# Attention weights loaded after all index tiles, first ternary loads held back, norm columns on VectorE instead of GpSimd, 17 instead of 19 products of zeros

## The chip, the cores and the metric

The kernel runs on the 8 cores of one Trainium2 chip, each core on its own two sequences out of 16. The metric is the device time in microseconds (us) of the slowest core. All cores run the same program, load their own slice of x and the same weights.

## What is computed

A two-layer transformer-like stack over x of shape (16, 256, 256), float32; every step is x = x + step(layernorm(x)):

```
x = x + gated recurrence(layernorm(x))   # two 16x16 block-diagonal gates, tanh/exp, h = a*h + x over 256 tokens
x = x + ffn_lut(layernorm(x))            # silu(n @ G.T) * (n @ U.T) @ Dn.T, weights = lut[idx], 688 inner columns, 16 table entries
x = x + attention(layernorm(x))          # attention across the 256 channels: softmax(q.T k) over channels, then Wo
x = x + ffn_ternary(layernorm(x))        # silu(gate) * up, rms norm, projection; weights quantized to 3 values in groups of 64
```

The weights of the second step aren't stored: they are int32 indices into a table of 16 values. Those of the fourth are float32 and are quantized in the kernel.

## The kernel before, in words

Each core holds its 512 tokens as 4 tiles of 128 tokens, two to a sequence (b = 0, 1). The five engines each have a program written out by hand as a list of calls (L392 to L432 for GpSimd, L540 to L691 for ScalarE, L914 to L1150 for VectorE, L1325 on for TensorE), and they meet only in semaphores. An engine takes its calls strictly in order, so that a call that waits holds up everything behind it.

What the change touches, and what the prediction speaks of:

- **Loads (SyncE, L295 to L315).** `load_idx(l)` (L280) fetches index tile l, of 9; there are four buffers, so from l = 4 on it waits until `powers(l - 4, ...)` has read the old one. `load_x(b)` (L277) fetches a sequence, `load_attention(n)` (L287) one of the four attention matrices, 256 KB each. These matrices are first used by `qk_product(0)`, in the second half of the kernel.
- **Ternary loads (GpSimd, `load_ternary(q)`, L321).** Six pieces of float32 weights, cast to bf16 on the way. Piece 1 is issued near the start, piece 0 after index tile 3 has landed; the others wait for a free buffer.
- **The weight lookup.** `powers(l, h)` (L794) turns the indices of tile l into small powers of two, in two halves; it waits for the tile. `masks(l)` (L804) turns them into bytes that are one or zero. Both are VectorE. `lookup(l, e)` on TensorE (L1190) multiplies the masks by a table, 12 products for each e of 0 to 3; `lookup(l, 0)` waits for `masks(l)`, and for `lookup_low(l - 2)` (VectorE, L813), which with `lookup_high` (ScalarE, L457) empties the PSUM bank.
- **Layer norms, k = 1 to 4, per sequence b.** VectorE makes statistics (`ln_stats`, `ln_mean`, `ln_var`), GpSimd the inverse root by a power (`ln_pow`, L375), and the odd token tile needs one more column of 128 numbers, minus mean times inverse root (`ln_shift`, L380, GpSimd, one `tensor_scalar` of one element per partition). `ln_norm_even` (VectorE, L783) normalizes the even tile, `ln_norm_odd` (ScalarE, L446) the odd one, and `ln_turn(k, t)` (TensorE, L1167) transposes tile t. After that `ln_copy` (ScalarE) and, for k = 2 and 4, `ln_low` (VectorE, L790) prepare the operand of the next products. In TensorE's list `ln_turn(1, 2)` stands between `lookup(2, 1)` and `lookup(2, 2)`.
- **Start of TensorE.** `warm_up(19)` (L1184, called at L1325) multiplies a tile of zeros 19 times, then the lookups begin.
- **First recurrence.** `ternary_abs(0)` (ScalarE, L491) is followed on TensorE by `ternary_sum(0, 0)` and `turn_back(0)`.
- **Attention.** `p_norm` (VectorE, L894) scales the softmax rows that `weighted(0)` waits for.
- **Last layer.** GpSimd adds up squares (`t_sum_up`, L384); VectorE has `t_mult` (L897) and `t_low` (L901).

The loop that a call belongs to can be read from its arguments; these lines show what the change moves on GpSimd:

```
def ln_shift(k, b):                      # GpSimd before, VectorE after
    t = b * ST + 1
    g.tensor_scalar(nr[k][:, t:t + 1], mv[k][:, t, 0:1], rs[k][:, t:t + 1], -1.0, ALU.mult, ALU.mult)...
def load_ternary(q):
    if q == 0:
        pool.wait_ge(idx_in[3], 16)
```

## Time and profile before

| | us |
|---|---|
| median of 3 runs | 126.19 (126.13 to 126.42) |
| the profiled execution, its own time | 126.54 |
| its span on the slowest core (core 7), first to last instruction | 125.0 |
| spans of the 8 cores | 124.0 to 125.0 |
| TensorE busy on core 7 | 116.2 (93% of the span) |
| VectorE, ScalarE, GpSimd busy | 100.9, 81.6, 36.3 |

The profile is taken on every core; what follows is core 7's if no other is named. Times in it are microseconds from that core's first instruction. What a run reports lies 1.5 us above the span of its slowest core. The names in a row are the program's tiles: `power` and `mask` are those of the lookup, `xn` the normalized tokens, `ln_ve`, `ln_rs` and `ln_nr` the columns of a layer norm, `q_b` and `q_a` ternary weights, `th_lo` the output of `t_low`.

### The profile page before, as it was taken

To read this page: it belongs to the slowest core of one execution; us is meant where nothing else is said; L and a number is where in the kernel's file an instruction comes from. 1 tells how busy PE (TensorE), PEld (TensorE's weight loads), DVE (VectorE), ACT (ScalarE), POOL (GpSimd) and SP (SyncE) were. 2 spreads that over 40 slices of the span, in tenths; PEclk is the share of its full clock that TensorE was granted. 3 is DMA by queue.
4 is the path that set the end of the run, shared out by engine and by line. 5 is a ranking of instruction groups with operands and counts; after the bars stand their busy time and mean duration, and the time that the engine had idled before them with its cause. 6 is when DMAs were issued, how large, how long until landed. Compare 5 with 4: busy or idle time off the path is not lost.

```text
span 125.0 us, 2755 instructions; the slowest of 8 cores (124.0 to 125.0 us)
## 1 busy us (share of the span) xinstructions
PE 116.2 (93%) x1011; PEld 86.2 (69%) x1011; DVE 100.9 (81%) x246; ACT 81.6 (65%) x165; POOL 36.3 (29%) x63
## 2 busy tenths in 40 slices
...
DMA packets 5293, 6.11 MB, mean 49 GB/s; under 512 B 544, under 2 KB 3872, under 8 KB 5280
## 3 DMA queue, kind: packets, MB, share of 16 engines
...
## 4 chain that ended last, share of the span: by engine, by line
PE 65%; DMA 9%; ACT 9%; DVE 7%; issue 3%; SPq 2%; POOL 2%; DVEq 0%; POOLq 0%; ACTq 0%
PE bank L1162 50%; PE bank L1199 10%; DMA idx<-gu_idx 9%; PE bank L1179 2%; PE bank L1252 2%; PE bank L1321 1%; DVE th_lo L902 1%; POOL ln_rs L378 1%; DVE n_lo L791 1%; SPq L285 1%; ACT L467 1%; ACT L479 1%; ACT g_a L467 1%; ACT g_m L473 1%; ACT fw_hi L458 1%
## 5 line engine op out<-in xcount | busy, mean ns | idle before, releaser
L1199 PE MATMUL bank<-mask,table 128*32 128x512 fp8e4 (+1 forms) x432 | 25.7, 378 | 1.0 <-DVE mask L810 1.0
L378 POOL TENSOR_TENSOR ln_rs<-ln_ve,minus_half 128x2 f32<-128x2 f32 x8 | 8.8, 1094 | 42.6 <-DVE ln_ve L781 42.6
L1199 PEld LDWEIGHTS bank<-mask,table 128*32 128x32 bf16 x432 | 10.8, 94 | 13.4 <-issue 2.7
L1162 PE MATMUL bank<-n_hi,tw 128*128 128x256 f32 x64 | 16.6, 295 | 1.9 <-DVE n_lo L791 1.9
L1162 PE MATMUL bank<-n_lo,tw 128*128 128x256 f32 x64 | 15.8, 282 | 0.0
L387 POOL TENSOR_TENSOR t_acc<-t_acc,t_sq 128x256 f32<-128x256 f32 x12 | 9.8, 816 | 16.3 <-ACT t_sq L538 15.9
L1162 PEld LDWEIGHTS bank<-n_hi,tw 128*128 128x128 f32 x64 | 12.2, 190 | 2.9 <-DVE n_lo L791 2.5
L1162 PE MATMUL bank<-n_hi,fw_hi 128*128 128x256 f32 x44 | 13.3, 302 | 0.0
L1162 PE MATMUL bank<-n_hi,fw_lo 128*128 128x256 f32 x44 | 12.4, 282 | 0.0
L1162 PE MATMUL bank<-n_lo,fw_hi 128*128 128x256 f32 x44 | 12.4, 282 | 0.0
L1162 PEld LDWEIGHTS bank<-n_lo,tw 128*128 128x128 f32 x64 | 12.2, 191 | 0.1
L810 DVE TENSOR_SCALAR mask<-power,step 128x2048 int32<-128x2048 bf16 (+1 forms) x9 | 11.1, 1239 | 0.0
L448 ACT ACTIVATE xn<-xr,ln_nr,ln_rs 128x256 f32<-128x256 f32 x8 | 4.8, 603 | 9.2 <-POOL ln_nr L382 9.2
L902 DVE TENSOR_TENSOR th_lo<-f_sh,th_hi 128x256 fp32r<-128x256 f32 x16 | 8.5, 547 | 1.8 <-ACT th_hi L532 1.8
L1162 PEld LDWEIGHTS bank<-n_hi,fw_hi 128*128 128x128 f32 x44 | 8.4, 191 | 0.8 <-issue 0.7
L798 DVE TENSOR_SCALAR power<-idx 128x1024 int16<-128x1024 int16 (+1 forms) x18 | 7.5, 437 | 1.7 <-DMA idx<-gu_idx 1.7
L498 ACT ACTIVATE q_s<-bank 128x512 bf16<-128x512 f32 x12 | 7.1, 595 | 2.5 <-PE bank L1252 2.5
L1162 PEld LDWEIGHTS bank<-n_hi,fw_lo 128*128 128x128 f32 x44 | 8.4, 191 | 0.2 <-issue 0.2
L1162 PEld LDWEIGHTS bank<-n_lo,fw_hi 128*128 128x128 f32 x44 | 8.4, 191 | 0.0
L1162 PE MATMUL bank<-td,th_hi 128*128 128x256 f32 x32 | 8.3, 291 | 0.0
L485 ACT ACTIVATE f_sh<-bank 128x256 f32<-128x256 f32 (+1 forms) x12 | 4.6, 380 | 5.4 <-PE bank L1162 5.2
L1188 PE MATMUL bank<-blank 128*128 128x512 bf16 x19 | 6.3, 505 | 1.9 <-DVE blank L703 1.9
...
## 6 DMA issues: line engine op xcount, KB each, us to landing
idx<-gu_idx SPq DMA_DIRECT2D x4, 256.0 KB, 6.4
q_b<-w_gu POOLq DMA_DIRECT2D x4, 256.0 KB, 5.3
idx<-dn_idx SPq DMA_DIRECT2D x3, 256.0 KB, 5.5
xr<-L_attn_x SPq DMA_DIRECT2D x2, 256.0 KB, 6.5
q_b<-w_pr POOLq DMA_DIRECT2D x2, 256.0 KB, 4.7
...
idx<-gr_idx SPq DMA_DIRECT2D x2, 192.0 KB, 9.3
qkw<-L_attn_Wq SPq DMA_DIRECT2D x1, 256.0 KB, 7.4
```

Of the source, the lines that this page charges most:

```text
L378: g.tensor_tensor(rs[k][:, tiles(b)], ve[k][:, tiles(b)], minus_half[:], ALU.pow)._wait_ge(ln_ve[k], b + 1).then_inc(ln_rs[k], 1)
L387: g.tensor_tensor(t_acc[b][:], t_acc[b][:], t_sq[b][m % 2][:], ALU.add)._wait_ge(t_s2[b], m + 1).then_inc(t_ac[b], 1)
L448: s.activation(xn[:, t, :], xr[:, t, :], ACT.Identity, scale=rs[k][:, t:t + 1], bias=nr[k][:, t:t + 1])._wait_ge(ln_nr[k], b + 1).then_inc ...
L467: s.activation(g_a[b][:, f, :], g_ta[b][:, f, :], ACT.Exp, scale=decay_1[:, f:f + 1], bias=decay_1[:, f:f + 1])._wait_ge(g_t[1], KT * b + ...
L485: s.activation(f_sh[b][m % FR][0:r, :], bank[F_BANK[b][m % 2]][0:r, 0:SEQ], ACT.Silu)._wait_ge(f_z[b], m + 1).then_inc(f_s[b], 1)
L498: s.activation(q_s[q % 2][:, j * LC:(j + 1) * LC], bank[TERN_BANK][:], ACT.Copy, scale=0.5 / GROUP)._wait_ge(q_z, 2 * q + j + 1).then_inc( ...
L798: ins = v.tensor_scalar(i16(power[l % PR][:, 2 * h:2 * h + 2, 0:w]), idx[l % IR][:, 0:2 * w].rearrange("p (j w) -> p j w", w=w), IDX_BIT - ...
L810: v.tensor_scalar(mask[l % MR][:, :, 0:w], power[l % PR][:, :, 0:w], step[:], BYTE_ZEROS, ALU.mult, ALU.add)._wait_ge(pw_ok, 2 * l + 2).th ...
L902: v.tensor_tensor(th_lo[:, m, seq(b)], t_sh[b][m % TR][:], f32(th_hi[:, m, seq(b)]), ALU.subtract)._wait_ge(t_hi[b], m + 1).then_inc(t_lo[ ...
L1162: ins = mm(place, l, r, start=first and begins, stop=last and i == len(terms) - 1, skip_group_check=True)
L1188: mm(bank[TERN_BANK][:], blank[:, 0:P], blank[:], start=True, stop=True)
L1199: last = mm(lookup_bank(l)[j * QUAD:(j + 1) * QUAD, :], table[:, e, k, :], hit[:, j, 0:w, e], start=(e, k) == (0, 0), stop=(e, k) == (GROU ...
```

## The change

It does these things: SyncE issues the index tiles 5 to 8 before the four attention matrices. `load_ternary(1)` moves from GpSimd's start to behind `gate_blocks()` and waits for index tile 5; `load_ternary(0)` waits for index tile 4 instead of 3. `ln_shift`, 8 calls, runs on VectorE. `warm_up` does 17 products. The calls on GpSimd, ScalarE and VectorE are reordered in many places; TensorE's list stays as it is but for the warm-up. The diff is cut where calls only change places in ScalarE's second half; it is shown with 12 columns of indentation taken off.

```diff
--- before.py
+++ after.py
@@ -300,14 +300,14 @@
 load_x(1)
 load_idx(3)
 load_idx(4)
+load_idx(5)
+load_idx(6)
+load_idx(7)
+load_idx(8)
 load_attention(0)
 load_attention(1)
 load_attention(2)
 load_attention(3)
-load_idx(5)
-load_idx(6)
-load_idx(7)
-load_idx(8)
 store(0)
 store(1)
 store(2)
@@ -320,8 +320,8 @@

 def load_ternary(q):
     i = q % 2
-    if q == 0:
-        pool.wait_ge(idx_in[3], 16)
+    if q < 2:
+        pool.wait_ge(idx_in[4 + q], 16)
     if q >= 2:
         pool.wait_ge(q_add, q - 1)
     if q < QGU:
@@ -377,10 +377,6 @@
         pool.wait_ge(con, 1)
     g.tensor_tensor(rs[k][:, tiles(b)], ve[k][:, tiles(b)], minus_half[:], ALU.pow)._wait_ge(ln_ve[k], b + 1).then_inc(ln_rs[k], 1)

-def ln_shift(k, b):
-    t = b * ST + 1
-    g.tensor_scalar(nr[k][:, t:t + 1], mv[k][:, t, 0:1], rs[k][:, t:t + 1], -1.0, ALU.mult, ALU.mult)._wait_ge(ln_rs[k], b + 1).then_inc(ln_nr[k], 1)
-
 def t_sum_up(m, b):
     if m > 1:
         pool.wait_ge(t_ac[b], m - 1)
@@ -389,43 +385,35 @@
 def t_pow(b):
     g.tensor_tensor(t_ri[:, tiles(b)], t_ms[:, tiles(b)], minus_half[:], ALU.pow)._wait_ge(t_var, b + 1).then_inc(t_rin, 1)

+first_step()
 spread_rows()
-load_ternary(1)
-first_step()
 identity()
 head_mask()
 ln_pow(1, 0)
-ln_shift(1, 0)
 gate_blocks()
+load_ternary(1)
 ln_pow(1, 1)
 load_ternary(0)
-ln_shift(1, 1)
 ln_pow(2, 0)
-ln_shift(2, 0)
 ln_pow(2, 1)
-ln_shift(2, 1)
 load_ternary(2)
 ln_pow(3, 0)
-ln_shift(3, 0)
 load_ternary(3)
 load_ternary(4)
 ln_pow(3, 1)
-ln_shift(3, 1)
 ln_pow(4, 0)
-ln_shift(4, 0)
 load_ternary(5)
 t_sum_up(1, 0)
+t_sum_up(2, 0)
 ln_pow(4, 1)
-t_sum_up(2, 0)
-ln_shift(4, 1)
 t_sum_up(3, 0)
 t_sum_up(4, 0)
 t_sum_up(5, 0)
 t_sum_up(6, 0)
+t_pow(0)
 t_sum_up(1, 1)
 t_sum_up(2, 1)
 t_sum_up(3, 1)
-t_pow(0)
 t_sum_up(4, 1)
 t_sum_up(5, 1)
 t_sum_up(6, 1)
@@ -540,8 +528,8 @@
 softplus(0)
 softplus(1)
 softplus(2)
+lookup_high(0)
 ln_norm_odd(1, 0)
-lookup_high(0)
 ln_copy(1, 0)
 gate_tanh(1, 0, 0)
 decay_square(0, 0)
@@ -550,8 +538,8 @@
 lookup_high(1)
 decay_square(1, 0)
 gate_tanh(0, 1, 0)
+decay(0, 0)
 ln_norm_odd(1, 1)
-decay(0, 0)
 multiplier(0)
 lookup_high(2)
 decay(1, 0)
@@ -562,16 +550,16 @@
 gate_tanh(0, 0, 1)
 gate_tanh(0, 1, 1)
 lookup_high(4)
+ternary_abs(1)
 gate_tanh(1, 0, 1)
-decay(0, 1)
-gate_tanh(1, 1, 1)
 decay_square(0, 1)
 ln_norm_odd(2, 0)
 lookup_high(5)
+decay(0, 1)
+ln_copy(2, 0)
+gate_tanh(1, 1, 1)
 decay_square(1, 1)
-ln_copy(2, 0)
 ternary_mean(0, 1)
-ternary_abs(1)
 decay(1, 1)
 lookup_high(6)
 f_silu(0, 0)
...
@@ -645,50 +633,50 @@
 t_square(1, 0)
 ternary_out(4)
 ternary_mean(5, 1)
+t_square(2, 0)
+t_silu(3, 0)
 t_high(2, 0)
-t_silu(3, 0)
-t_square(2, 0)
-t_high(3, 0)
 t_silu(4, 0)
 t_square(3, 0)
+t_high(3, 0)
 t_silu(5, 0)
 t_high(4, 0)
-t_square(4, 0)
+t_high(5, 0)
 ln_norm_odd(4, 1)
 t_silu(6, 0)
+t_square(4, 0)
 ln_copy(4, 1)
 t_square(5, 0)
+t_square(6, 0)
+t_high(6, 0)
 t_silu(7, 0)
...
@@ -780,6 +768,10 @@
 def ln_var(k, b):
     v.tensor_scalar(ve[k][:, tiles(b)], mv[k][:, tiles(b), 1], LN_EPS, None, ALU.add)._wait_ge(ln_mv[k], ST * (b + 1)).then_inc(ln_ve[k], 1)

+def ln_shift(k, b):
+    t = b * ST + 1
+    v.tensor_scalar(nr[k][:, t:t + 1], mv[k][:, t, 0:1], rs[k][:, t:t + 1], -1.0, ALU.mult, ALU.mult)._wait_ge(ln_rs[k], b + 1).then_inc(ln_nr[k], 1)
+
 def ln_norm_even(k, b):
     t = b * ST
     if k > 1:
@@ -912,106 +904,110 @@
                            xr[:, t, :], ALU.mult, ALU.add)._wait_ge(t_y[b], 1).then_inc(y_ok[b], 1)

 clear_blank()
+byte_steps()
 groups()
-byte_steps()
 table_parts()
+gate_bias()
 table_spread(0)
 table_spread(1)
+table_spread(2)
+softplus(0)
 powers(0, 0)
+softplus(1)
 powers(0, 1)
-table_spread(2)
+softplus(2)
 masks(0)
 ln_stats(1, 0)
-softplus(0)
 ln_stats(1, 1)
 ln_mean(1, 0)
-softplus(1)
+softplus(3)
 ln_mean(1, 1)
+softplus(4)
+ln_var(1, 0)
 powers(1, 0)
-ln_var(1, 0)
 powers(1, 1)
-softplus(2)
+softplus(5)
 masks(1)
-softplus(3)
+ln_shift(1, 0)
 ln_norm_even(1, 0)
-gate_bias()
 ln_stats(1, 2)
-softplus(4)
 ln_stats(1, 3)
-softplus(5)
+softplus(6)
+lookup_low(0)
 ln_mean(1, 2)
 ln_mean(1, 3)
 powers(2, 0)
+ln_var(1, 1)
 powers(2, 1)
-lookup_low(0)
-softplus(6)
-ln_var(1, 1)
+softplus(7)
 powers(3, 0)
-softplus(7)
 powers(3, 1)
 softplus(8)
 masks(2)
 masks(3)
+lookup_low(1)
+ln_shift(1, 1)
 ln_norm_even(1, 1)
-lookup_low(1)
 gated_x(0)
 powers(4, 0)
+powers(4, 1)
 clamp_square(0)
-powers(4, 1)
-powers(5, 0)
 masks(4)
 normalized_x(0)
+lookup_low(2)
+powers(5, 0)
+recurrence(0, 0)
 powers(5, 1)
-lookup_low(2)
-recurrence(0, 0)
+powers(6, 0)
 recurrence(1, 0)
 masks(5)
 lookup_low(3)
 add_to_x(1, 0)
-powers(6, 0)
 ln_stats(2, 0)
 ln_stats(2, 1)
 ln_mean(2, 0)
-powers(6, 1)
 ln_mean(2, 1)
 gated_x(1)
 ln_var(2, 0)
 lookup_low(4)
+powers(6, 1)
+ln_norm_even(2, 0)
+ln_shift(2, 0)
 masks(6)
-ln_norm_even(2, 0)
 ln_low(2, 0)
 lookup_low(5)
+clamp_square(1)
 powers(7, 0)
 ternary_clamp(0)
 powers(7, 1)
-masks(7)
 powers(8, 0)
 powers(8, 1)
-clamp_square(1)
-lookup_low(6)
+masks(7)
 f_mult(0, 0)
 masks(8)
+lookup_low(6)
 normalized_x(1)
 recurrence(0, 1)
 lookup_low(7)
 recurrence(1, 1)
 f_mult(1, 0)
+lookup_low(8)
 add_to_x(1, 1)
-lookup_low(8)
 ln_stats(2, 2)
+f_mult(2, 0)
+f_low(0, 0)
 ln_stats(2, 3)
 ln_mean(2, 2)
 ln_mean(2, 3)
-f_mult(2, 0)
-f_low(0, 0)
+ln_var(2, 1)
+f_mult(3, 0)
 f_low(1, 0)
-ln_var(2, 1)
+ln_shift(2, 1)
+ln_norm_even(2, 1)
 f_low(2, 0)
-f_mult(3, 0)
-ln_norm_even(2, 1)
+f_low(3, 0)
 f_mult(4, 0)
 ternary_cut(0)
-f_low(3, 0)
 f_low(4, 0)
 f_mult(5, 0)
 ln_low(2, 1)
...
@@ -1028,23 +1024,24 @@
 ln_stats(3, 1)
 ln_mean(3, 0)
 ln_mean(3, 1)
+ternary_clamp(1)
 ln_var(3, 0)
 f_mult(1, 1)
-ternary_clamp(1)
 ternary_cut(1)
+ln_shift(3, 0)
 f_mult(2, 1)
 ln_norm_even(3, 0)
-f_low(1, 1)
 ternary_sign(1)
 ternary_signed(1)
 f_mult(3, 1)
+f_low(1, 1)
 f_low(2, 1)
 ternary_hat(1)
 f_mult(4, 1)
 ternary_sub(1)
+ternary_add(1)
 f_low(3, 1)
 f_low(4, 1)
-ternary_add(1)
 ternary_clamp(2)
 ternary_cut(2)
 qk_odd(0)
@@ -1063,23 +1060,25 @@
 ln_mean(3, 2)
 ln_mean(3, 3)
 s_recip(0)
-ln_var(3, 1)
 p_norm(0, 0)
 p_norm(0, 1)
+ln_var(3, 1)
+ln_shift(3, 1)
 ln_norm_even(3, 1)
 ternary_clamp(3)
 ternary_cut(3)
 add_to_x(3, 0)
 ln_stats(4, 0)
+ln_mean(4, 0)
 ternary_sign(3)
 ternary_signed(3)
-ln_mean(4, 0)
 ln_stats(4, 1)
 ternary_hat(3)
+ternary_sub(3)
 ln_mean(4, 1)
 ln_var(4, 0)
-ternary_sub(3)
 qk_odd(1)
+ln_shift(4, 0)
 ternary_add(3)
 ln_norm_even(4, 0)
 s_max(1)
...
@@ -1097,54 +1096,55 @@
 ternary_hat(4)
 t_low(0, 0)
 ternary_sub(4)
+t_mult(2, 0)
+ternary_add(4)
 t_low(1, 0)
-ternary_add(4)
-t_mult(2, 0)
 add_to_x(3, 1)
 ln_stats(4, 2)
 ln_stats(4, 3)
+ternary_clamp(5)
 ln_mean(4, 2)
-ternary_clamp(5)
 ln_mean(4, 3)
 t_mult(3, 0)
 ln_var(4, 1)
+t_low(2, 0)
 ternary_cut(5)
-t_low(2, 0)
 t_mult(4, 0)
+t_mult(5, 0)
+ln_norm_even(4, 1)
+ln_shift(4, 1)
+t_low(3, 0)
 ternary_sign(5)
-ln_norm_even(4, 1)
-t_mult(5, 0)
-t_low(3, 0)
 t_low(4, 0)
 ternary_signed(5)
 t_mult(6, 0)
 ln_low(4, 1)
+t_mult(7, 0)
 ternary_hat(5)
-t_mult(7, 0)
+t_mult(0, 1)
 ternary_sub(5)
...
@@ -1322,7 +1322,7 @@
                       stop=part is not t_acc[b])
     last.then_inc(t_sz[b], 1)

-warm_up(19)
+warm_up(17)
 lookup(0, 0)
 lookup(0, 1)
 lookup(0, 2)
```

## Rows read from the trace of the kernel before

**Rows 1.** All cores: span of each and granted TensorE clock

```profile
core 0: 124.0 us, clock 1.000
...
core 5: 124.9 us, clock 1.000
...
core 7: 125.0 us, clock 1.000
```

**Rows 2.** TensorE's waits on core 7: in total, times, longest

```profile
PE bank L1162 <- DVE n_lo L791: 1.9, 2, 1.2
...
PE bank L1199 <- DVE mask L810: 1.0, 1, 1.0
PE bank L1162 <- DVE p_n L895: 0.6, 1, 0.6
PE bank L1252 <- ACT q_a L493: 0.2, 1, 0.2
```

**Rows 3.** Windows, core 7: length, busy (PE, PEld, DVE, ACT, POOL), PEclk, DMA share, GB/s

```profile
26.00:74.50 48.50, 48.50 (x471) 37.40 (x470) 41.49 (x92) 32.49 (x62) 5.66 (x8) 1.00 0.08 13
```

```profile
11.00:15.40 4.40, 4.40 (x50) 2.41 (x47) 3.38 (x14) 3.19 (x5) 2.97 (x6) 1.00 0.92 256
```

**Rows 4.** Timeline of TensorE, core 7, start: start, length, idle before

```profile
1.88 6.29 PE L1188 MATMUL bank<-blank 128*128 128x512 bf16 x19 [1.88 <-DVE blank L703]
8.10 3.77 PE L1199 MATMUL bank<-mask,table 128*32 128x512 fp8e4 x60
```

**Rows 5.** Timeline of VectorE, core 7, 7 to 20 us

```profile
7.45 0.43 DVE L773 BATCH_NORM_STATS2 ln_st<-xr 128x6 f32<-128x256 f32 x1 [0.37 <-DMA xr<-L_attn_x]
...
15.50 0.43 DVE L798 TENSOR_SCALAR power<-idx 128x1024 int16<-128x1024 int16 x1 [1.11 <-DMA idx<-gu_idx]
...
16.49 2.47 DVE L810 TENSOR_SCALAR mask<-power,step 128x2048 int32<-128x2048 bf16 x2
18.89 0.41 DVE L787 TENSOR_SCALAR xn<-xr,ln_mv,ln_rs 128x256 f32<-128x256 f32 x1
19.21 0.68 DVE L814 TENSOR_TENSOR fw_lo<-bank,fw_hi 128x512 fp32r<-128x512 f32 x1
```

**Rows 6.** DMA by window of issue, core 7: KB, us to landing

```profile
q_b<-w_gu POOLq DMA_DIRECT2D x1, 256.0 KB, 11.7
```

```profile
idx<-gu_idx SPq DMA_DIRECT2D x1, 256.0 KB, 11.5
```

```profile
idx<-gr_idx SPq DMA_DIRECT2D x1, 192.0 KB, 8.2
```

```profile
q_b<-w_gu POOLq DMA_DIRECT2D x1, 256.0 KB, 5.6
```

**Rows 7.** Timeline of VectorE on core 0

```profile
8.02 0.42 DVE L773 BATCH_NORM_STATS2 ln_st<-xr 128x6 f32<-128x256 f32 x1
...
17.73 0.40 DVE L787 TENSOR_SCALAR xn<-xr,ln_mv,ln_rs 128x256 f32<-128x256 f32 x1
```

**Rows 8.** Timeline of VectorE on core 5

```profile
8.28 0.42 DVE L773 BATCH_NORM_STATS2 ln_st<-xr 128x6 f32<-128x256 f32 x1
...
13.22 0.43 DVE L773 BATCH_NORM_STATS2 ln_st<-xr 128x6 f32<-128x256 f32 x1 [1.29 <-DMA xr<-L_attn_x]
...
18.85 0.41 DVE L787 TENSOR_SCALAR xn<-xr,ln_mv,ln_rs 128x256 f32<-128x256 f32 x1
```

**Rows 9.** Timeline of GpSimd, core 7

```profile
9.38 1.60 POOL L378 TENSOR_TENSOR ln_rs<-ln_ve,minus_half 128x2 f32<-128x2 f32 x1 [2.26 <-DVE ln_ve L781]
...
16.65 2.36 POOL L382 TENSOR_SCALAR ln_nr<-ln_mv,ln_rs 128x1 f32<-128x1 f32 x1
```

**Rows 10.** Groups by shape, VectorE: count, busy us, mean ns, idle before

```profile
L781 DVE TENSOR_SCALAR ln_ve<-ln_mv 128x2 f32<-128x2 f32 x8 | 1.3, 162 | 0.1
```

**Rows 11.** Timelines of VectorE and GpSimd, core 7, 102 to 104.3 us

```profile
102.55 1.74 DVE L902 TENSOR_TENSOR th_lo<-f_sh,th_hi 128x256 fp32r<-128x256 f32 x2
```

```profile
102.40 1.61 POOL L387 TENSOR_TENSOR t_acc<-t_acc,t_sq 128x256 f32<-128x256 f32 x2
```

More of the change, by code:

```diff
@@ L581, in _ @@
             lookup_high(8)
+            f_high(0, 0)
             ternary_mean(1, 0)
             f_silu(2, 0)
-            f_high(0, 0)
             f_high(1, 0)
+            f_high(2, 0)
             f_silu(3, 0)
-            f_high(2, 0)
             f_high(3, 0)
@@ L599, in _ @@
             ternary_mean(1, 1)
-            f_high(1, 1)
             f_silu(2, 1)
             ln_norm_odd(3, 0)
+            f_high(1, 1)
+            f_silu(3, 1)
             f_high(2, 1)
             ternary_abs(2)
-            f_silu(3, 1)
+            ln_copy(3, 0)
             f_silu(4, 1)
-            ln_copy(3, 0)
             f_high(3, 1)
@@ L669, in _ @@
             t_square(0, 1)
+            t_high(1, 1)
             ternary_out(5)
```

33 lines of the change are left out of this document (14 added, 19 removed).

## The prediction, made before the changed kernel was run

> **What bounds the kernel now.** I read the cores first, since the slowest one is the metric: 124.0 us on core 0, 124.9 on core 5, 125.0 on core 7 [rows 1]. One program with 1 us between cores points to something that differs by core, and the loads do. TensorE's waits come next: on core 7 only 1.0 us for masks, 0.2 us for q_a, 0.6 us for p_n, and 1.9 us in two waits for n_lo (1.2 and 0.7) [rows 2]. Between 26.0 and 74.5 us TensorE is busy without a gap [rows 3]: whatever TensorE gains before 26 us should come through to 74.5 us, provided that VectorE (41.5 of 48.5 us busy there) keeps up. So the question is when TensorE gets through the first 26 us, and on which core.
>
> There VectorE sets the pace. On core 7 it waits 0.37 us for x and 1.11 us for index tile 3, until 15.50; `masks(2)`, behind that tile in its list, starts at 16.49, and TensorE's 1.0 us follows. The even tile of `ln_norm_even(1, 1)` starts at 18.89 and `ln_turn(1, 2)` can't come before it ends [rows 5]. Core 0 never waits for tile 3 and starts the same call at 17.73 [rows 7]. That is 1.16 us ahead of core 7, beside a span that is 1.0 us shorter: this call is the milestone I count by. On core 5 the hold-up is another one: its statistics begin late, at 8.28, then VectorE sits 1.29 us waiting for the second half of x, and the call starts at 18.85 [rows 8].
>
> The reason for late tiles is what is in flight. Index tile 3 took 11.5 us to land, the first ternary piece 11.7 us [rows 6]. Between 11.0 and 15.4 us the engines moved 256 GB/s [rows 3], 1.13 MB, more than four times the tile that VectorE was waiting for. The four matrices are 1.05 MB, and nothing needs them for another 40 us.
>
> **The change, part by part.**
>
> *Loads.* With the matrices and the ternary piece out of the first 10 us, 1.3 MB or more leaves the traffic, about 5 us at 256 GB/s. I take the waits for tile 3 and for the second half of x as gone: up to 1.11 + 0.3 us on core 7 (the 0.3 is a shorter wait for tile 1 of the same kind), 1.29 us on core 5, 0 on core 0. The first tile and the first half of x were issued before any of that; I count no gain for them, and up to 0.4 us as the bound (core 7 waits 0.37 us for x).
>
> *VectorE's order up to the milestone.* Core 0 shows the stretch without waits: 8.02 to 17.73, 9.7 us [rows 7]. Added to it is `lookup_low(1)`, now ahead of `ln_norm_even(1, 1)`: 0.68 us, of which the next call overlaps some 0.09, as 18.89 + 0.41 against a next start at 19.21 shows [rows 5]: 0.6 us. Added too are two `ln_shift`. VectorE's nearest small operation takes 0.16 us [rows 10]; with that overlap about 0.1 each, 0.2. Removed are four small ones that now come before `masks(0)`, 0.3 to 0.4 us. Sum 9.7 + 0.6 + 0.2 - 0.4 = 10.1 us.
>
> Milestones after: core 7 at 7.45 + 10.1 = 17.55, 1.3 us sooner; core 5 at 8.28 + 10.1 = 18.4, 0.45 sooner; core 0 at 18.1, 0.4 us later. On core 0 the masks come no later, so TensorE now waits about 0.4 us at `ln_turn(1, 2)`, where before it did not.
>
> *ln_shift on VectorE.* On GpSimd the one-element operation took 2.36 us while two masks ran on VectorE (16.49 to 18.96), and ended just behind them [rows 5, 9]. That held `ln_norm_odd(1, 1)`, and with it ScalarE's chain to `ternary_abs(0)`, for which TensorE waits 0.2 us on core 7. I count that 0.2 us as a gain on all cores. The eight calls cost VectorE 0.8 us in all; after 26 us that hides in its idle time, and VectorE waits for `ln_rs` at those places anyway, for `ln_norm_even`. With no idle time left it would be 0.6 us.
> The Trainium skill ("SBUF — State Buffer", Who interferes with whom) says that VectorE and GpSimd take turns at a shared port pair by an exclusive lock, and that the descriptors of a DMA from GpSimd wait for it as well. The trace agrees on the first half. By the rule alone the moved ternary issues, now amid powers and masks, would be late and the sum 0.3 us smaller.
>
> *Ternary loads.* `load_ternary(1)` now stands on GpSimd between `gate_blocks` and `ln_pow(1, 1)` and waits for index tile 5. Behind it in the queue are `ln_pow(1, 1)`, `load_ternary(0)` and all later powers; `ln_shift(1, 1)` and all of VectorE's list wait for `ln_pow(1, 1)`. Tile 5 took 8.2 us with 1.05 MB of matrices ahead of it, 4.1 us at 256 GB/s; without them an estimate of 4.1 us, issued at about 9.7, lands at 13.8. What hides it is VectorE, which reaches `ln_shift(1, 1)` at 17.5 or later. Cost 0; bounds 0 and 1.5 us (below). Piece 0 took 5.6 us with the masks beside it [rows 6]; issued as late as 17.3 it lands at 22.9, and `ternary_abs(0)` is due at about 23.4. Cost 0, cover 0.5 us.
>
> *Warm-up.* 19 products take 6.29 us, ending as the lookups start at 8.10 [rows 4]. Two fewer end 0.4 to 0.7 us sooner. The gain is 0: `lookup(1, 0)` waits for `masks(1)` in any case, and VectorE's milestone does not ask for it. If the first mask is late, TensorE idles up to 0.4 us more; the granted clock of core 7 is 1.000, 2.4 GHz, over the whole span [rows 1], the 1.0 us wait before 17.8 us included, so I expect no fall.
>
> *Later.* `ln_var(3, 1)` moves behind the two `p_norm` calls that TensorE waits for: one small operation, 0.1 us gained of the 0.6. In the last layer two `t_low` took 1.74 us instead of 0.84, beside two sums on GpSimd [rows 11], ahead of the `ln_low(4, 1)` for which TensorE waits 0.7 us. The order changes on both engines there. Bounds: all 0.7 gained, or 0.3 lost since the power now starts behind one more sum. I take 0.25, a third of it, since the contention moves and does not vanish. The other n_lo wait (1.2 us) is the chain transpose, copy, subtract, and stays. The remaining swaps of calls I cost at nothing: they fill places where ScalarE and VectorE wait for TensorE.
>
> **Sum.** Early: core 7 from 125.0 by 1.3 + 0.2 to 123.5; core 5 from 124.9 by 0.45 + 0.2 to 124.25; core 0 from 124.0 by -0.4 + 0.2 to 124.2. The slowest is now about 124.25, 0.75 less than 125.0. With 0.1 and 0.25 later the gain is 1.1 us. The profiled execution took 126.54, so 125.4; the median of the runs shown lies 0.35 lower, at 126.19, and so I say 125.1.
>
> **The rivals.**
> 1. *The tiles don't come sooner from moving the matrices.* If transfers land in the order of issue, the matrices never stood ahead of tile 3 or x; only the ternary piece did: 0.26 MB written and twice that read, 1.0 to 2.0 us at 256 GB/s. Core 7 is then still rid of most of its wait, but core 5 keeps 0.3 to 0.8 us of its 1.29. Its milestone moves by 0.1 instead of 0.45 to the good, or goes the other way by as much; gain 0.4 in all, 125.8. Against it: 1.13 MB moved while one tile of 0.26 was awaited. For it: the ternary piece, issued at 3.5, and tile 3, issued at 3.9, landed within 0.2 us of each other [rows 6]. [...] 0.15.
> 2. *More than I count.* Also the first tile and x come 0.4 us sooner, and the 0.7 us wait goes: 0.75 + 0.4 + 0.1 + 0.7 = 1.95, 124.2. For it speaks that the ternary piece is issued at 3.5 us, while the first half of x is still on its way. 0.12.
> 3. *Nothing.* Core 0's kind of delay, 0.4 us or somewhat more, falls on the slowest core, and the last layer loses 0.3: 126.2 within 0.25. The milestone's 0.6 us more of VectorE work speaks for it. 0.12.
> 4. *Slower.* Tile 5 is as slow as before, 8.2 us [rows 6]: it lands at 17.9, the ternary issue takes 0.6, the power 0.7 to 1.6 (1.60 in [rows 9]), and `ln_norm_even(1, 1)` begins at 20.1 or so, 1.2 to 1.3 us later than before on cores 5 and 7. With 0.1 back: about 127.4. It decides once the tile lands later than 16.5. Against it is the missing 1.05 MB ahead of it. 0.11.
>
> **How the numbers follow.** My own case has 0.50, 125.1, in itself 124.6 to 125.6. About 0.2% (0.25 us) is what a measurement of this kernel can tell from no change. Faster by more than that: 0.50 + 0.12 + most of rival 1, 0.14 = 0.76. Same: 0.12. Slower: 0.12. The range 124.2 to 126.2 takes in rivals 1 to 3 at their middle and leaves rival 4 and the edges out.
>
> **What would show it.** On every core no VectorE wait for index tile 3 and none for the second half of x; `masks(2)` on core 7 at 15.5 or sooner instead of 16.49; TensorE's 1.0 us wait for masks gone, and in its place 0.3 to 0.6 us for xn at `ln_turn(1, 2)`, at 18.0 to 18.8 us; the q_a wait gone; a spread between cores that follows the first statistics alone; `ln_nr` at 0.16 us on VectorE; index tile 5 landed by 14. I'm wrong if VectorE still waits for a tile after 12 us (rival 1), if GpSimd waits on tile 5 past 16.5 (rival 4), if the milestone takes more than 10.6 us from the first statistics, or if TensorE shows new waits between 26 and 74.5 us.

## The result: 0.45% faster, half of what was forecast

The changed kernel takes 125.61 us (median of 7 runs, 125.39 to 125.88). The kernel before, run beside it, takes 126.28. The ratio is 0.9955, 95% interval 0.9943 to 0.9967. The forecast was 125.1, a gain of 1.1 us; by the ratio the gain is 0.57. One execution of the kernel before (136.97 us) fell in a slower state; such executions are left out of every ratio, span and mean here. The profiled execution of the changed kernel took 125.47 us. Its cores, the span of each and the granted clock:

```profile
core 0: 123.0 us, clock 0.995
...
core 2: 123.6 us, clock 1.000
...
core 7: 123.4 us, clock 0.995
```

Core 0 is 1.0 us shorter than in [rows 1], core 7 1.6 us, and the slowest core 1.4 us (125.0 to 123.6). But the reported time fell only by 1.07, from 126.54 to 125.47: what lies outside the span has grown from 1.5 us to 1.9. That is a finding of its own (below).

TensorE's waits on the slowest core, 2, against [rows 2]:

```profile
PE bank L1188 <- DVE blank L691: 1.9, 1, 1.9
PE bank L1162 <- DVE n_lo L783: 1.2, 1, 1.2
PE bank L1179 <- DVE xn L779: 0.6, 1, 0.6
PE bank L1162 <- DVE p_n L887: 0.4, 1, 0.4
PE bank L1252 <- ACT q_a L481: 0.2, 1, 0.2
```

The second wait for n_lo is gone on every core, and so is that for `masks(2)`, at 17.8 us in [rows 2]; on cores 3 and 7 TensorE now waits 1.0 and 0.7 us for `masks(1)`, at 11.4 us. A wait for `xn` at `ln_turn(1, 2)` has come, of 0.5 to 0.6 us on every core. The q_a wait of 0.2 us shown here is another one than that of [rows 2]: it lies at 63.8 us. The one ahead of `turn_back(0)`, near 25 us, is gone on all eight cores. The timeline of VectorE on core 2 shows where it is from (start, length, idle time before):

```profile
17.95 0.69 DVE L806 TENSOR_TENSOR fw_lo<-bank,fw_hi 128x512 fp32r<-128x512 f32 x1 [0.86 <-ACT fw_hi L446]
18.55 0.20 DVE L773 TENSOR_SCALAR ln_nr<-ln_mv,ln_rs 128x1 f32<-128x1 f32 x1
18.68 0.41 DVE L779 TENSOR_SCALAR xn<-xr,ln_mv,ln_rs 128x256 f32<-128x256 f32 x1
```

VectorE is no longer late for want of a tile. It stands idle for 0.86 us until ScalarE's `lookup_high(1)` (`fw_hi`) is done, and only then come `lookup_low(1)` and the call that TensorE waits for. TensorE's start on core 2, against [rows 4]:

```profile
1.87 6.64 PE L1188 MATMUL bank<-blank 128*128 128x512 bf16 x17 [1.87 <-DVE blank L691]
8.44 3.61 PE L1199 MATMUL bank<-mask,table 128*32 128x512 fp8e4 x60
```

And 26 to 74.5 us, with the window of the heavy traffic, against [rows 3] (columns as there):

```profile
26.00:74.50 48.50, 48.28 (x469) 37.29 (x469) 41.81 (x95) 33.02 (x63) 3.28 (x5) 1.00 0.11 17
11.00:15.40 4.40, 4.28 (x53) 2.16 (x46) 4.40 (x18) 2.97 (x4) 3.70 (x7) 1.00 0.41 84
```

In 11.0 to 15.4 us the engines now move 84 GB/s instead of 256, and VectorE is busy all of the 4.40 us instead of 3.38. GpSimd's wait for index tile 5 is at most 1.2 us, on core 1 (below), where the tile is there by 13.03 us, before the 13.8 estimated:

```profile
13.03 1.02 POOL L334 DMA_DIRECT2D q_b<-w_gu  x1 [1.21 <-DMA idx<-gr_idx]
14.07 2.43 POOL L378 TENSOR_TENSOR ln_rs<-ln_ve,minus_half 128x2 f32<-128x2 f32 x1
15.81 0.79 POOL L334 DMA_DIRECT2D q_b<-w_gu  x1
```

Last, the fourth layer norm of the second sequence, on VectorE of core 2:

```profile
102.43 0.42 DVE L894 TENSOR_TENSOR th_lo<-f_sh,th_hi 128x256 fp32r<-128x256 f32 x1
102.77 0.68 DVE L859 TENSOR_TENSOR q_a<-q_a,q_s 128x1024 bf16<-128x1024 bf16 x1
103.37 0.41 DVE L891 TENSOR_TENSOR f_sh<-f_sh,bank 128x256 f32<-128x256 f32 x1
103.70 0.68 DVE L783 TENSOR_TENSOR n_lo<-bank,n_hi 128x512 fp32r<-128x512 f32 x1
```

### The profile page after: what moved, and what is told of

Same layout as the page of the kernel before. It is cut to its first block, busy times and chain, and to the rows that moved or that the text cites. A ratio compares the mean times of both kernels' runs of the same rounds, so it can differ in the third digit from the quotient of the medians.

```text
span 123.6 us, 2752 instructions; the slowest of 8 cores (122.8 to 123.6 us)
## 1 busy us (share of the span) xinstructions
PE 116.0 (94%) x1009; PEld 86.3 (70%) x1009; DVE 100.0 (81%) x254; ACT 81.8 (66%) x165; POOL 27.3 (22%) x55
## 3 DMA queue, kind: packets, MB, share of 16 engines
q0 software_dynamic: 1632, 1.57, 10.1%
## 4 chain that ended last, share of the span: by engine, by line
PE 79%; DVE 8%; ACT 4%; DMA 4%; issue 2%; DVEq 0%; POOLq 0%
PE bank L1162 49%; PE bank L1199 18%; PE bank L1188 5%; DMA q_b<-w_gu 4%; PE bank L1179 3%; PE bank L1252 2%; PE bank L1321 2%; DVE n_lo L783 1%; ACT fw_hi L446 1%; ACT q_a L481 1%; PE bank L1218 1%; ACT g_ta L451 1%; DVE f_sh L834 1%; DVE xr L754 1%; DVE q_a L863 1%
## 5 line engine op out<-in xcount | busy, mean ns | idle before, releaser
L378 POOL TENSOR_TENSOR ln_rs<-ln_ve,minus_half 128x2 f32<-128x2 f32 x8 | 6.1, 765 | 48.0 <-DVE ln_ve L769 47.8
L891 DVE TENSOR_TENSOR f_sh<-f_sh,bank 128x256 f32<-128x256 f32 x16 | 6.6, 412 | 3.0 <-ACT f_sh L517 3.0
L446 ACT ACTIVATE fw_hi<-bank 128x512 fp32r<-128x512 f32 (+1 forms) x6 | 3.3, 556 | 8.2 <-PE bank L1199 8.2
L1162 PE MATMUL bank<-td,th_lo 128*128 128x256 f32 x32 | 8.0, 282 | 0.0
```

Of the source, the lines that this page charges most:

```text
L378: g.tensor_tensor(rs[k][:, tiles(b)], ve[k][:, tiles(b)], minus_half[:], ALU.pow)._wait_ge(ln_ve[k], b + 1).then_inc(ln_rs[k], 1)
L446: s.activation(lookup_dst(l, fw_hi, fd_hi), lookup_bank(l), ACT.Copy)._wait_ge(mk_used, GROUPS * (l + 1)).then_inc(lk_hi, 1)
L891: v.tensor_tensor(h, h, bank[T_BANK[b][m % 2]][:, SEQ:2 * SEQ], ALU.mult)._wait_ge(t_s[b], m + 1).then_inc(t_h[b], 1)
L1162: ins = mm(place, l, r, start=first and begins, stop=last and i == len(terms) - 1, skip_group_check=True)
```

## The experiments

Each kernel was run beside the kernel before, whose median was 126.1 to 126.2, save for the four of the third group, where it was 126.91 with spans 0.8 us longer; those are compared only with the kernel before of their own group. Two numbers are read from every run: its slowest span, and the rest of its time, which I call the outside. For the kernel before the outside is 1.55 us, with all of its runs between 1.49 and 1.68. Means over the runs:

| kernel | median us | ratio, 95% | slowest span | outside |
|---|---|---|---|---|
| before (beside these) | 126.15 | 1 | 124.6 | 1.55 |
| changed | 125.61 | 0.9955 (0.9943 to 0.9967) | 123.71 | 1.88 |
| e1_late | 125.40 | 0.9939 (0.9927 to 0.9951) | 123.76 | 1.57 |
| e2_loads | 126.05 | 0.9993 (0.9981 to 1.0004) | 124.50 | 1.56 |
| e3_low | 125.53 | 0.9956 (0.9943 to 0.9969) | 123.58 | 1.89 |
| e4_shift | 126.57 | 1.0044 (1.0028 to 1.0059) | 124.70 | 1.96 |
| e5_warm19 | 125.87 | 0.9971 (0.9957 to 0.9986) | 123.94 | 1.89 |
| e6_extra | 126.61 | 1.0058 (1.0031 to 1.0085) | 124.96 | 1.91 |
| e7_pool | 124.97 | 0.9900 (0.9878 to 0.9922) | 123.38 | 1.54 |
| e8_both | 125.03 | 0.9908 (0.9887 to 0.9929) | 123.47 | 1.55 |
| e9_four | 126.38 | 1.0020 (1.0001 to 1.0038) | 124.89 | 1.56 |
| e10_sixteen | 127.15 | 1.0076 (1.0054 to 1.0097) | 125.55 | 1.54 |
| e11_act | 127.14 | 1.0077 (1.0063 to 1.0091) | 125.52 | 1.58 |
| e12_loads17 | 125.98 | 0.9995 (0.9974 to 1.0016) | 124.54 | 1.56 |
| e18_ternary | 127.00 | 1.0067 (1.0044 to 1.0089) | 125.53 | 1.53 |
| e19_matrices | 126.08 | 0.9991 (0.9973 to 1.0009) | 124.54 | 1.56 |
| before (third group) | 126.91 | 1 | 125.38 | 1.55 |
| e13_six | 127.34 | 1.0027 (1.0005 to 1.0050) | 125.56 | 1.80 |
| e15_ten | 127.02 | 1.0007 (0.9984 to 1.0030) | 125.44 | 1.61 |
| e16_twelve | 127.62 | 1.0066 (1.0034 to 1.0097) | 125.93 | 1.74 |
| e17_after8 | 127.42 | 1.0023 (0.9996 to 1.0051) | 125.74 | 1.58 |

**The order of the last layer alone.**

```diff
 # kernel before, with the changed order of the last layer on VectorE, ScalarE and GpSimd; shown: GpSimd, in part
-t_sum_up(1, 0); ln_pow(4, 1); t_sum_up(2, 0); ln_shift(4, 1)
+t_sum_up(1, 0); t_sum_up(2, 0); ln_pow(4, 1); ln_shift(4, 1)
```

> The kernel before, with only the calls of the last layer in the changed order (VectorE from ternary_hat(4) on, ScalarE's last block, the squares on GpSimd; ln_shift stays on GpSimd). Between weighted(0) and the sum of squares the changed kernel's stage is 0.84 us shorter. If the order alone does it: the stretch from the first t_up product to the first sum of squares is 16.5 us instead of 17.34 and the time falls by about 0.8 us against the kernel before. If it was ln_shift's move to VectorE, the stretch stays near 17.3 and the time falls by less than 0.2 us. My prediction counted 0.25.

0.77 us faster: as much as the whole change gives, if not more. Why, the timeline of VectorE shows, first in the kernel before, core 7:

```profile
102.55 1.74 DVE L902 TENSOR_TENSOR th_lo<-f_sh,th_hi 128x256 fp32r<-128x256 f32 x2
104.21 0.68 DVE L867 TENSOR_TENSOR q_a<-q_a,q_s 128x1024 bf16<-128x1024 bf16 x1
104.81 0.41 DVE L899 TENSOR_TENSOR f_sh<-f_sh,bank 128x256 f32<-128x256 f32 x1
105.14 0.68 DVE L791 TENSOR_TENSOR n_lo<-bank,n_hi 128x512 fp32r<-128x512 f32 x1
```

ScalarE, same core:

```profile
103.79 0.60 ACT L455 ACTIVATE n_hi<-bank 128x512 fp32r<-128x512 f32 x1
```

`n_hi` is there at 104.39 and `ln_low(4, 1)` starts at 105.14, 0.75 us late, behind a ternary call and a product for which TensorE does not wait then. In e1_late, core 7, ScalarE and VectorE:

```profile
102.44 0.60 ACT L455 ACTIVATE n_hi<-bank 128x512 fp32r<-128x512 f32 x1
```

```profile
101.80 0.42 DVE L902 TENSOR_TENSOR th_lo<-f_sh,th_hi 128x256 fp32r<-128x256 f32 x1
102.14 0.68 DVE L867 TENSOR_TENSOR q_a<-q_a,q_s 128x1024 bf16<-128x1024 bf16 x1
102.74 0.41 DVE L899 TENSOR_TENSOR f_sh<-f_sh,bank 128x256 f32<-128x256 f32 x1
103.08 0.69 DVE L791 TENSOR_TENSOR n_lo<-bank,n_hi 128x512 fp32r<-128x512 f32 x1
```

The same two calls still stand ahead of `n_lo`, but they are done in time, and `n_lo` starts 0.04 us after `n_hi` is there. What has changed is how long the calls before them take. No `t_low` is drawn out now (0.42 each, where two took 1.74), and neither is the call ahead of them, `ln_norm_even(4, 1)`, in the kernel before and in e1_late:

```profile
101.61 0.69 DVE L787 TENSOR_SCALAR xn<-xr,ln_mv,ln_rs 128x256 f32<-128x256 f32 x1
```

```profile
100.81 0.41 DVE L787 TENSOR_SCALAR xn<-xr,ln_mv,ln_rs 128x256 f32<-128x256 f32 x1
```

From this call to `n_lo` VectorE takes 3.53 us before and 2.27 in e1_late, with five calls between in both. The two drawn-out `t_low` (0.9 us) and the drawn-out `xn` (0.3 us) make up the 1.26 us of difference. Before, GpSimd adds up squares beside all three (between 101.4 and 104.0 us); in e1_late its next sums start at 102.49, when the last `t_low` is done. From the start of the products that follow `n_lo` for the first sequence to the first row sums TensorE needs 16.4 us on every core, before 17.3.

**The loads alone.**

```diff
+load_idx(5) to load_idx(8), ahead of load_attention(0) to load_attention(3)
+load_ternary(1) behind gate_blocks(), waiting for index tile 5; load_ternary(0) for tile 4
```

> The kernel before, with only the loads changed: index tiles 5 to 8 ahead of the matrices on SyncE, the first ternary load behind gate_blocks with its wait for index tile 5, the other waiting for tile 4. If the prediction is right that in-flight matrices and ternary piece hold up index tile 3 and the second half of x, no core waits for these two, the cores' turn_back(0) lies near core 0's 25.0 us, and the slowest core gains 0.5 to 1.0 us. If transfers land in the order of issue and the matrices don't matter, some cores still wait 0.3 us or more for tile 3 or the second half of x, gain 0.2 to 0.5. If GpSimd's new wait costs, a core waits on it beyond 15 us and the gain is none.

The waits for tile 3 and for the second half of x are gone on all eight cores, `ln_norm_even(1, 1)` starts at 17.14 to 17.97 instead of 17.70 to 18.89, and the time does not move: the slowest span is 0.1 us shorter. On average over the cores `ln_norm_even(1, 1)` starts 0.8 us sooner, but TensorE reaches `turn_back(0)` only 0.4 us sooner. The cores that end last are now 2 and 3, at 124.5 and 124.7, just as long as in the kernel before. TensorE on core 3 and on core 4 of e2_loads:

```profile
1.87 7.12 PE L1188 MATMUL bank<-blank 128*128 128x512 bf16 x19 [1.87 <-DVE blank L703]
8.92 3.58 PE L1199 MATMUL bank<-mask,table 128*32 128x512 fp8e4 x60
```

```profile
1.88 5.55 PE L1188 MATMUL bank<-blank 128*128 128x512 bf16 x19 [1.88 <-DVE blank L703]
7.61 3.86 PE L1199 MATMUL bank<-mask,table 128*32 128x512 fp8e4 x60 [0.18 <-DVE mask L810]
```

The same 19 products take 7.12 us on one core and 5.55 on the other, whose span is 123.4. On core 3 mask 0 is ready at 7.6 (6.32 + 1.28), and the lookups start at 8.92. TensorE is behind VectorE there.

What TensorE waits for next shows why VectorE's gain is lost. Here are TensorE and ScalarE on core 3 of the kernel before, then VectorE there:

```profile
25.30 0.39 PE L1252 MATMUL bank<-q_a,group_ones 128*128 128x512 bf16 x1 [0.44 <-ACT q_a L493]
```

```profile
15.71 0.47 ACT L463 ACTIVATE g_ta<-bank,bias_h 128x256 f32<-128x256 f32 x1 [0.62 <-PE bank L1162]
24.20 1.04 ACT L493 ACTIVATE q_a<-q_b 128x1024 bf16<-128x1024 bf16 x1
```

```profile
17.94 0.40 DVE L787 TENSOR_SCALAR xn<-xr,ln_mv,ln_rs 128x256 f32<-128x256 f32 x1
```

In the kernel before, TensorE waits 0.2 to 0.5 us for `q_a`, the output of `ternary_abs(0)`, on all eight cores, just ahead of `turn_back(0)`. ScalarE runs without a gap from its first `gate_tanh` (`g_ta`, which waits for the products for the gates of the first recurrence, behind TensorE's first lookups) to the end of `q_a`: 9.53 us on cores 0, 1, 3 and 6. On the other four it has one gap, of 0.2 to 1.0 us, on core 7:

```profile
16.69 0.60 ACT L473 ACTIVATE g_m<-g_ta,decay 128x255 f32<-128x255 f32 x1 [1.04 <-DVE decay L753]
```

`decay` is the last of the small `softplus` calls; VectorE did it at 16.42 us, behind the tile for which it had waited until 15.50. That is how the late tile lengthened the path: through this column, and not through `masks(2)` or `ln_norm_even(1, 1)`, since TensorE, having waited for both, still had to wait for `q_a`. In e2_loads the gap is gone and the stretch takes 9.53 or 9.54 us on all eight cores. What is left is TensorE's own start: `turn_back(0)` comes 16.6 to 17.1 us after the first lookup. Core 3 never had the gap, and its lookups begin as late as before (8.96 and 8.92), so it gains nothing.

**Fewer products of zeros.** e5_warm19 is the changed kernel with `warm_up(19)`; e12_loads17 is e2_loads with `warm_up(17)`.

> The changed kernel with 19 instead of 17 products of zeros. The prediction costed this at nothing because VectorE paces the start. New theory: where the clock rises late, 19 products end near 9.0 us instead of 8.1, later than the first mask, and TensorE itself then paces that core, which is often the slowest. It expects first lookups up to 9.0 us on some cores, turn_back(0) there 0.3 to 0.6 us later, and 0.1 to 0.5 us more time. The prediction's view expects no change within 0.15 us.

> The kernel before with the loads of e2_loads and 17 warm-up products instead of 19. Theory: with the index waits gone, the cores that end last are those whose products at the start run on into the first lookup, so two fewer give 0.25 to 0.4 us: 125.75, 0.997. Rival: the time hangs on other places after 26 us, and neither part does anything: 126.05, 0.999, as e2_loads.

In the changed kernel the two products are worth 0.23 us of span (123.94 to 123.71), where the forecast said nothing; the intervals of the two ratios overlap, so it is likely and not certain. With the loads alone they are worth nothing that can be seen (slowest span 124.54 against 124.50): my theory fell there. The start of the lookups differs by up to 1.4 us between the cores of one execution, which hides a gain of this size.

**Which loads.**

```diff
 # e18_ternary: only the two ternary pieces moved, with their waits
 # e19_matrices: only load_attention(0) to (3) moved behind load_idx(8)
```

> The kernel before with the ternary pieces moved and made to wait as in the change, the four matrices left ahead of index tiles 5 to 8. By rival 1 (only the piece stood ahead of tile 3) VectorE's waits for tile 3 and the second half of x are below 0.3 us on every core. By the prediction (the matrices share the engines with tile 3) 0.5 us or more stay on some cores. By rival 4 tile 5 lands near 17.9 us, GpSimd waits 4 us or more for it, ln_norm_even(1, 1) begins about 1 us later and the time is 127 or more.

> The kernel before with only the four matrices moved behind index tiles 5 to 8; tile 5 and 6 then take their place in the queue. By rival 1 the waits for tile 3 and x stay as they were on the late cores (0.5 to 1.3 us) and the time is 126.2. By the prediction they shrink to a half or less.

With the piece alone no core waits for tile 3 or the second half of x. With the matrices alone core 2 still waits for tile 3, and core 1 0.66 us for x. VectorE on core 2 of e19_matrices:

```profile
14.47 0.43 DVE L798 TENSOR_SCALAR power<-idx 128x1024 int16<-128x1024 int16 x1 [0.73 <-DMA idx<-gu_idx]
```

So the piece is enough, as rival 1 had it: with it out of the way and the matrices in place no core waits. Whether the matrices add to the waits while the piece is there is not shown. With them moved two cores wait, 1.4 us in sum, against six and 3.9 us in the kernel before; but in the traces of the other kernels that have its loads the sum lies anywhere between 0.3 and 5.9 us. What the matrices do is hold up tile 5. GpSimd on core 5 of e18_ternary, and VectorE behind it:

```profile
16.15 1.63 POOL L334 DMA_DIRECT2D q_b<-w_gu  x1 [2.78 <-DMA idx<-gr_idx]
17.80 0.72 POOL L378 TENSOR_TENSOR ln_rs<-ln_ve,minus_half 128x2 f32<-128x2 f32 x1
```

```profile
18.56 0.41 DVE L787 TENSOR_SCALAR xn<-xr,ln_mv,ln_rs 128x256 f32<-128x256 f32 x1 [0.91 <-POOL ln_rs L378]
```

That is rival 4 in a smaller size (GpSimd waits 2.3 to 3.0 us for the tile, not 4), and it costs 0.85 us. The two halves of this edit belong together: the piece moved alone makes the kernel slower. The Trainium skill ("DMA: Bandwidth & Descriptors", Queues, rings and completion order) says that each DMA engine takes a queue's descriptors in ring order and goes round between the queues. The traces agree: the matrices, on the queue of the index tiles, leave no wait for the tile issued ahead of them (e18_ternary) and up to 3.0 us for the one behind; the piece, on GpSimd's queue, delays tile 3 (a wait of 0.73 us with it in e19_matrices, none without).

**The new wait for xn.** e3_low is the changed kernel with `lookup_low(1)` behind `ln_norm_even(1, 1)`.

> The changed kernel with lookup_low(1) put back behind ln_norm_even(1, 1). In the changed kernel VectorE idles 0.35 to 1.06 us at lookup_low(1), which waits for ScalarE's lookup_high(1), and TensorE then waits 0.5 to 0.6 us for xn at ln_turn(1, 2). If that wait is what keeps the early gain small, TensorE's xn wait goes, turn_back(0) comes 0.6 to 1.0 us sooner (or as far as ScalarE's chain to ternary_abs(0) allows, at least 0.3) and the time falls by 0.3 to 0.9 us against the changed kernel. If ScalarE's chain is the true bound, the wait only moves to ternary_sum(0, 0) as a q_a wait and the time moves by less than 0.2 us.

The wait for xn goes, `ln_norm_even(1, 1)` starts at 16.2 to 17.4, and TensorE is at `turn_back(0)` 0.3 us sooner on average. Yet the time falls by 0.08 us, which is less than can be told apart. In place of the wait for xn TensorE waits again just ahead of `turn_back(0)` on all eight cores, 0.4 to 0.8 us, here core 4, its slowest:

```profile
24.71 0.39 PE L1252 MATMUL bank<-q_a,group_ones 128*128 128x512 bf16 x1 [0.54 <-ACT q_a L481]
```

ScalarE's stretch from `g_ta` to `q_a` takes 9.53 or 9.54 us here, as it does in the changed kernel: the wait for xn lay in its shadow. `turn_back(0)` comes 17.0 us after the first lookup on six cores of the changed kernel, and 16.9 to 17.2 us after it on all eight of e3_low; the 0.3 us is for the most part an earlier start and two shorter waits for `masks(1)`.

**ln_shift on VectorE.** e4_shift is the kernel before with that move alone; e7_pool is the changed kernel with `ln_shift` back on GpSimd, each right behind its `ln_pow`; e8_both is e7_pool with the edit of e3_low.

```diff
+ln_shift(k, b) on VectorE ahead of ln_norm_even(k, b)      # e4_shift
-ln_shift(k, b) on VectorE                                  # e7_pool
```

> The kernel before with ln_shift on VectorE, each call just ahead of its ln_norm_even, nothing else changed. Prediction: 0.2 us gained, through xn odd and ScalarE's chain to ternary_abs(0); the q_a wait on core 7 goes. Rival: VectorE's chain is the bound and eight more calls cost it: 0 to 0.2 us slower.

> The changed kernel with ln_shift back on GpSimd, each call right behind its ln_pow. If the move to VectorE is what costs time outside the span, this one has 1.5 to 1.6 us beyond its span and is 0.2 to 0.5 us faster than the changed kernel, that is 125.1 to 125.4. If the shorter chain to the odd token tile is worth more than that, it is slower than the changed kernel: the shift is held up behind the masks, and the q_a wait of TensorE grows by 0.3 us or more.

> The changed kernel with both undone: lookup_low(1) behind ln_norm_even(1, 1), and ln_shift on GpSimd. If the gains of these two add, 124.8 to 125.2 us, faster than either kernel by 0.4 us or more, with the xn wait gone and 1.5 to 1.6 us beyond the span. If the odd tile's column then comes too late, TensorE waits for ScalarE's q_a and it is no faster than 125.4.

The move alone makes the kernel slower, by 0.4 us in the medians, nearly all of it outside the span (1.96 against 1.55), and taking it out of the change makes it 0.64 us faster. e7_pool is the best kernel of this study: 124.97, 1.0% below the kernel before and better than the changed one; with the edit of e3_low on top (e8_both) it stays where it is. By the means, 0.33 of it lie in the span (123.71 to 123.38) and 0.34 outside it (1.88 to 1.54). The 0.33 in the span is less sure: the move alone added 0.1 there.

**What lies outside the span.** Eight one-element operations were added to the kernel before, ahead of the eight `ln_norm_even`, into a tile that nobody reads; then 4, 16, 6, 10 and 12, and eight on ScalarE instead.

```diff
+v.tensor_scalar(spare[:, n:n + 1], mv[k][:, t, 0:1], rs[k][:, t:t + 1], -1.0, ALU.mult, ALU.mult)._wait_ge(ln_rs[k], b + 1)
```

> The kernel before, with GpSimd's ln_shift kept and eight more VectorE operations of the same form into a spare tile, whose results nothing reads. Kernels with ln_shift on VectorE took 1.85 to 1.94 us more than the span of their slowest core, those without 1.49 to 1.62. If eight more instructions on VectorE cause that, this kernel too has 1.85 to 1.95 us beyond its span and is 0.2 to 0.5 us slower than the kernel before. If it is GpSimd's missing instructions, it has 1.5 to 1.6 and is at most 0.2 us slower.

> The kernel before with four one-element operations of ln_shift's form added to VectorE's list (layers 3 and 4), into a spare tile. The time of a run minus its slowest span was 1.56 us for the kernel before and 1.91 with eight such operations. Each instruction costs its share (theory T1): 1.73 us, within 0.05. It is one step that falls due once VectorE's list passes some length (rival R1): either 1.56 or 1.91, nothing between. It hangs on the operations in the first 26 us (rival R2): 1.56, since these stand later. Time about 126.3 by T1.

> The kernel before with sixteen such operations on VectorE, two at each place. T1, a share for each: the time minus the slowest span 2.26 us (1.56 + 16 x 0.044). R1, one step: 1.91, the same as with eight. In both cases the time is at least that of eight, 126.6; by T1 126.9 or more.

> The kernel before with eight one-element operations of ln_norm_odd's form added to ScalarE's list instead, into a spare tile. If the part outside the span hangs on VectorE's list alone: 1.56 us as before, and a time of 126.2 to 126.4, from some 0.2 us each on ScalarE in places of which a few are on the path. If it hangs on the length of any engine's list or of the whole program: 1.8 to 1.9 us, and 126.5 or more.

Eight further instructions on VectorE give 1.91, the same as in the changed kernel, with GpSimd's list as it was: the cause is VectorE's list. But four give 1.56 and sixteen 1.54. Both my theories fell, a share for each instruction and a step that stays. On ScalarE, eight add 0.9 us of span and nothing outside.

> The kernel before with six further one-element operations on VectorE (252 instructions in its list by the profile's count). The time minus the slowest span was 1.56 us with 0, 4 and 16 further ones, 1.91 with 8. Theory (only lengths near 254 have it): 1.9 if the stretch of lengths begins by 252, 1.56 if later. Rival (it is what stands at the end of a run by chance of the layout of that one kernel, not length): 1.56.

> The same with ten (256). Theory: 1.9 if the stretch of lengths that has it is still open at 256, 1.56 if not; with 16 it was closed.

> The same with twelve (258). Theory: one connected stretch, so 1.56 here if it is 1.56 at ten; 1.9 only if it is 1.9 at ten.

> The changed kernel with eight further one-element operations on VectorE (262 in its list, the same length as the kernel before with sixteen). Theory, the length of VectorE's list decides: the time minus the slowest span falls from 1.88 back to 1.56 us, while the spans grow by 0.1 to 0.5 us from the added work: 125.4 to 125.8, so no slower than the changed kernel although it does more. Rival, it is ln_shift's place in the changed kernel and not the length: 1.88 stays, and the time is 125.8 to 126.1.

Six give 1.80, ten 1.61, twelve 1.74; one connected stretch of lengths, as I had it, is refuted as well. The changed kernel with eight further instructions (262 in VectorE's list by the profile, as in e10_sixteen) is back at 1.58: more work, and the 0.3 us outside are gone. So it is no property of `ln_shift`. All twenty kernels go by the number of instructions that the profile counts on VectorE: with 246 of them (nine kernels) the outside is 1.53 to 1.58 us, with 250 1.56, with 252 1.80, with 254 (five kernels, the changed one among them) 1.88 to 1.96, with 256 1.61, with 258 1.74, and with 262 (two kernels) 1.54 and 1.58. One trace of it is left in the DMA packets at the instruction queue q14 (number, MB, share), in the window from 120 us on. e16_twelve, core 2:

```profile
q14 instruction: 1, 0.01, 0.3%
```

The kernel before has none there, nor has any of those traced with 250 to 256. In e16_twelve (258) this packet starts between 126.4 and 126.6 us, where the span ends at 124.7, and so on every core, 1.7 to 2.1 us behind the last instruction; in the two with 262 it starts at 122.4 to 123.5 us, inside the span. The Trainium skill ("Runtime: NRT & Kernel Launch", Instruction fetch mechanics) says that an engine's instructions are fetched in blocks of 256 while it runs, the cost mostly hidden. The lists here, 246 to 262, are near that, and e16_twelve shows a fetch outside the span. But the changed kernel's trace doesn't show one there, and the values for 6, 10 and 12 further ones follow no rule that I can give. Why the number matters stays open.

## Why the forecast was twice too large

- **Waits for tiles and x, 0.75 us early.** This is the step that failed. The waits are gone on every core, as forecast, but removing them is worth 0.1 us of the slowest span (e2_loads), not 0.75. The prediction took VectorE's call `ln_norm_even(1, 1)` as the milestone for every core, from cores 0, 5 and 7. Cores 3 and 4 of the same trace speak against it: the call starts at 17.94 and 18.44 us, and their spans are 124.7 and 124.2. What decides is a path of which the prediction had only the end, a 0.2 us wait on core 7: TensorE's first lookup, its gate products, 9.53 us of ScalarE without a gap up to `q_a`, then `turn_back(0)`. A late tile, or on core 5 a late half of x, lengthened it only through the `decay` column, by 0.6 us on core 5 and 1.0 on core 7, and not at all on core 3, whose span of 124.7 was therefore a floor for the loads: 0.3 us below the slowest core. The prediction then took another 0.35 us off for the distance to the median. The mean slowest span of the kernel before is 124.6 where its profiled execution has 125.0, so part of the waits was probably counted twice.
- **The milestone, 10.1 us from the first statistics.** Wrong too, but without a price that can be seen. The call began at 18.28 on core 5, 11.5 us after its first statistics, and 18.49 on core 7 instead of 17.55. I put `lookup_low(1)` in at its length, 0.6 us, and not at what it waits for: on all eight cores VectorE stands 0.35 to 1.06 us for `fw_hi`. On six of them the call comes 10.2 us after TensorE's first lookup, whatever the statistics did. e3_low takes that wait away, and the time does not move beyond the noise.
- **Warm-up at 0.** Probably wrong in size: the path begins with TensorE's first lookup, and on cores 2, 3 and 6 of the kernel before it starts when the products end (8.6 to 9.0 us), later than its mask is ready. The prediction had read core 7 alone. Two products fewer are worth some 0.2 us in the changed kernel (e5_warm19) and nothing that can be seen with the loads alone (e12_loads17).
- **ln_shift at 0, and 0.2 us gained for q_a.** Wrong in sign. The slow `ln_shift` on GpSimd, done at 19.01 us on core 7, held nothing: ScalarE began `ln_norm_odd(1, 1)` at 19.24, right behind its own previous call. The wait for q_a ahead of `turn_back(0)` did go in the change, but it is gone in e7_pool too, where `ln_shift` is on GpSimd: TensorE arrives later, after its wait for xn. On VectorE each call takes 0.20 us and not the 0.16 assumed, and 0.33 us is lost outside the span, where I had no term at all: I carried the 1.5 us over as a constant. The prediction also named the lock on the shared port pair ("SBUF — State Buffer" in the Trainium skill, Who interferes with whom), by which the moved issues would be late. They took 0.6 to 1.3 us, and VectorE never waited for what stands behind them, so the 0.3 us of that term is not seen here.
- **The last layer at 0.25.** Right in place, mis-sized: 0.84 us in the profile, 0.83 in the slowest span of e1_late over its runs. I looked at the drawn-out `t_low` and took a third of a wait of 0.7, on the ground that the contention moves and does not vanish. At this place it vanished: in the new order GpSimd's sums no longer run beside these calls, none of them is drawn out, and TensorE's whole wait of 0.7 us went.
- **p_n.** The 0.6 us was core 7's alone; on the other seven cores the wait was 0.46 us, and it is 0.44 now. The 0.1 us forecast is 0.02 there.
- **The rivals.** Of rival 1's mechanism it is shown that the matrices alone leave no wait ahead of them (e18_ternary); its consequence is wrong: core 5 kept no wait, since the piece is moved too. Rival 4 does not happen in the change (1.2 us of wait at most, hidden) and does happen without the matrices' move. Rival 3's delay for xn came on all cores.

In sum the forecast was 0.75 + 0.1 + 0.25; over the runs the change gives 0.83 in the last layer (e1_late), 0.05 more in the span (0.89 in all), and loses 0.33 outside it. The 0.05 is small because what the rest gains (0.38, the span of e7_pool against that of e1_late) is taken back by `ln_shift` (0.33, against the changed kernel). That the measured time lies inside the range is owed to errors of both signs. Where those 0.38 us come from is only half settled, as the loads alone, with 17 products or 19, give 0.1. In the profiled executions they lie ahead of 26 us: against e1_late, `turn_back(0)` comes 0.47 us sooner in e7_pool on average over the cores, and the first lookup 0.54 us sooner. But that start moves by itself from one execution to the next, and the new order of ScalarE and VectorE in the first 75 us, which e7_pool has besides, was not tried alone.
